# A two-layer attention recommender: feed-forward products and scores on the four 64x64 quarters of TensorE, scaled tokens brought by transpositions

### Which function is being tuned?

```python
seq = (item_emb[input_ids] + pos_emb[None]) * mask
for i in range(2):
    q = _layernorm(seq, ln1_g[i], ln1_b[i])
    Q, K, V = q @ Wq[i] + bq[i], seq @ Wk[i] + bk[i], seq @ Wv[i] + bv[i]
    scores = Q @ K.T / 8            # keys whose tokens sum to 0, and later keys, get NEG
    attn = softmax(scores) * query_mask
    x = attn @ V + q
    x = res = _layernorm(x, ln2_g[i], ln2_b[i])
    x = relu(x @ W1[i] + b1[i]) @ W2[i] + b2[i]
    seq = (x + res) * mask
return _layernorm(seq, lnf_g, lnf_b)[:, -1, :] @ out_item_emb.T      # [2048, 25000]
```

### What was edited?

- `quarters` replaces the two feed-forward loops: it waits for both lanes, then issues four products of 64x64 weights by 512 columns. Rows of half `ab` of lane `v` go to the output half `ab ^ v`, so that lane 1's halves change places in the first product and change back in the second.
- `scores` takes both lanes at once, with the same placement, so lane 1's score bank has its halves swapped; the call for lane 1 moves ahead of points e and f. The selector `ksel` of lane 1, the query flags `qrow` (through `qtok`, one column group wider) and the index into `PT` of lane 1 follow the swap.
- The scaled tokens `QT` reach the bank of weights times values by `transpose` in place of a product with the identity, two tiles at a time, each pair followed by its four products of weights times values.

```diff
@@ -139,7 +139,8 @@
         sz = {k: sb("sz_" + k, [P, LANES, 2, TILES]) for k in
               ("sum", "diff", "m2", "rho", "tmp", "rstd")}
         st = {k: sb("st_" + k, [P, LANES, TILES]) for k in
-              ("max", "den", "rden", "rq", "qs", "qsr", "qtok", "qrow")}
+              ("max", "den", "rden", "rq", "qs", "qsr", "qrow")}
+        qtok = sb("st_qtok", [P, LANES + 1, TILES])
         kflag = [sb(f"kflag{g}", [P, LANES, 32]) for g in GR]
         kflagT = [sb(f"kflagT{g}", [P, P], BF16) for g in GR]
         XLM = sb("XLM", [P, D])
@@ -372,8 +373,14 @@
                 dve.wait_ge(const_in, 16)
                 at = 0
                 for name, tile in CW:
-                    if name != "ident":
-                        nc.vector.tensor_copy(tile[:], cstage[:, at:at + tile.shape[1]]).then_inc(const_set, 1)
+                    here = cstage[:, at:at + tile.shape[1]]
+                    if name == "ksel":
+                        nc.vector.tensor_copy(tile[0:32], here[0:32]).then_inc(const_set, 1)
+                        for ab in range(2):
+                            nc.vector.tensor_copy(tile[32:64].rearrange("p (x a i) -> p a x i", a=2, i=S)[:, ab],
+                                                  here[32:64].rearrange("p (x a i) -> p a x i", a=2, i=S)[:, 1 - ab]).then_inc(const_set, 1)
+                    elif name != "ident":
+                        nc.vector.tensor_copy(tile[:], here).then_inc(const_set, 1)
                     at += tile.shape[1]
             def weights(step):
                 bv = row0[:, 2, :]
@@ -421,7 +428,7 @@
             engine.wait_ge(loaded, 16 * LOADS)
             engine.wait_ge(cleared, CLEARED_ALL)
             engine.wait_ge(set_act, SET_ACT)
-            engine.wait_ge(const_set, len(CW) - 1)
+            engine.wait_ge(const_set, len(CW) - 1 + 2)
             engine.wait_ge(set_dve, SET_DVE)
             engine.wait_ge(idflag_made, 1)
         def sequence_made(engine, n, u):
@@ -565,15 +572,14 @@
             if second is not None:
                 for v, u in lanes2:
                     pe.wait_ge(act_g[g2], AL[g2].at(n2, "pT", v))
-                    for x in range(PAIRS):
-                        nc.tensor.matmul(pl[u][:, x * P:(x + 1) * P], QT[u][:, x * P:(x + 1) * P], ident[:],
-                                         start=(x == 0), stop=False, skip_group_check=True)
                     for t in range(TILES):
+                        if t % 2 == 0:
+                            nc.tensor.transpose(pl[u][:, t * D:(t + 2) * D], QT[u][:, t * S:(t + 2) * S], ident[:])
                         for s in range(2):
                             h = slice(64 * s, 64 * s + 64)
-                            m = nc.tensor.matmul(pl[u][h, t * D:(t + 1) * D], PT[v][h, t * S:(t + 1) * S],
+                            m = nc.tensor.matmul(pl[u][h, t * D:(t + 1) * D], PT[v][h, (t ^ v) * S:(t ^ v) * S + S],
                                                  VG[h, u].rearrange("p x f -> p (x f)")[:, t * D:(t + 1) * D],
-                                                 start=False, stop=(t == TILES - 1), skip_group_check=True)
+                                                 start=False, stop=(t % 2 == 1), skip_group_check=True)
                     m.then_inc(pe_g[g2], 1)
             multiply(pe, point("b"))
             if first is not None:
@@ -605,6 +611,16 @@
                 pe.wait_ge(act_row, AR.at(done, "a2T"))
                 nc.tensor.matmul(pr[:, P:P + D], rT[:], wv2[:], start=True, stop=True).then_inc(pe_row, 1)
             multiply(pe, point("d"))
+            def quarters(ready, w, of):
+                for v, u in lanes2:
+                    pe.wait_ge(act_g[g2], AL[g2].at(n2, ready, v))
+                for ab in range(2):
+                    h = slice(64 * ab, 64 * ab + 64)
+                    for v, u in lanes2:
+                        to = 64 * (ab ^ v)
+                        m = nc.tensor.matmul(pl[u][to:to + 64, :], bd[w][h, h], of[u][h, :], start=True, stop=True, skip_group_check=True)
+                        if ab == 1:
+                            m.then_inc(pe_g[g2], 1)
             def values(v, u):
                 pe.wait_ge(act_g[g], AL[g].at(n, "g", v))
                 nc.tensor.matmul(pl[u][:], ones_b[:], bv3[:], start=True, stop=False, skip_group_check=True)
@@ -620,23 +636,27 @@
                         m = nc.tensor.matmul(pm[:, at:at + 2], KT[u][:, x * P:(x + 1) * P], bdg[:],
                                              start=True, stop=True, skip_group_check=True)
                 m.then_inc(pe_g[g], 1)
-            def scores(v, u):
-                pe.wait_ge(act_g[g], AL[g].at(n, "v", v))
-                nc.tensor.matmul(pl[u][:], maskid[:], later[:], start=True, stop=False, skip_group_check=True)
-                for x in range(PAIRS):
-                    nc.tensor.matmul(pl[u][:, x * P:(x + 1) * P], ksel[32 * v:32 * v + TILES, x * P:(x + 1) * P],
-                                     kflagT[g][32 * v:32 * v + TILES, :], start=False, stop=False, skip_group_check=True)
+            def scores():
+                for v, u in lanes:
+                    pe.wait_ge(act_g[g], AL[g].at(n, "v", v))
+                    nc.tensor.matmul(pl[u][:], maskid[:], later[:], start=True, stop=False, skip_group_check=True)
+                    for x in range(PAIRS):
+                        nc.tensor.matmul(pl[u][:, x * P:(x + 1) * P], ksel[32 * v:32 * v + TILES, x * P:(x + 1) * P],
+                                         kflagT[g][32 * v:32 * v + TILES, :], start=False, stop=False, skip_group_check=True)
                 for k in range(TILES):
                     for ab in range(2):
                         h = slice(64 * ab, 64 * ab + 64)
-                        m = nc.tensor.matmul(pl[u][h, k * S:(k + 1) * S], G[v][h, k * S:(k + 1) * S], KT[u][h, k * S:(k + 1) * S],
-                                             start=False, stop=(k == TILES - 1), skip_group_check=True)
-                m.then_inc(pe_g[g], 1)
+                        for v, u in lanes:
+                            to = 64 * (ab ^ v)
+                            m = nc.tensor.matmul(pl[u][to:to + 64, k * S:(k + 1) * S], G[v][h, k * S:(k + 1) * S], KT[u][h, k * S:(k + 1) * S],
+                                                 start=False, stop=(k == TILES - 1), skip_group_check=True)
+                            if (k, ab) == (TILES - 1, 1):
+                                m.then_inc(pe_g[g], 1)
             if first is not None:
                 values(*lanes[0])
                 values(*lanes[1])
                 query_sums()
-                scores(*lanes[0])
+                scores()
             table_pe(pe, table[1])
             multiply(pe, point("e"))
             if rows is not None:
@@ -644,8 +664,6 @@
                 if first is not None:
                     pe.wait_ge(dve_g[g], DL[g].at(n, "qs"))
                 nc.tensor.transpose(pm[0:D, AT_T:AT_T + P], Q2[:], ident[:]).then_inc(pe_row, 1)
-            if first is not None:
-                scores(*lanes[1])
             multiply(pe, point("f"))
             if rows is not None:
                 pe.wait_ge(act_row, AR.at(rows, "qT"))
@@ -668,16 +686,12 @@
                 nc.tensor.matmul(pr[:], rsel[:], flag2[:], start=False, stop=False, skip_group_check=True)
                 nc.tensor.matmul(pr[:], maskid[:], other[:], start=False, stop=True, skip_group_check=True).then_inc(pe_row, 1)
             if second is not None:
-                for v, u in lanes2:
-                    pe.wait_ge(act_g[g2], AL[g2].at(n2, "yT", v))
-                    nc.tensor.matmul(pl[u][:], bd["w1"][:], QT[u][:], start=True, stop=True).then_inc(pe_g[g2], 1)
+                quarters("yT", "w1", QT)
             if done is not None:
                 end_pe(pe, done, "h")
             multiply(pe, point("h"))
             if second is not None:
-                for v, u in lanes2:
-                    pe.wait_ge(act_g[g2], AL[g2].at(n2, "hT", v))
-                    nc.tensor.matmul(pl[u][:], bd["w2"][:], KT[u][:], start=True, stop=True).then_inc(pe_g[g2], 1)
+                quarters("hT", "w2", KT)
             if second is not None:
                 for v, u in lanes2:
                     pe.wait_ge(dve_g[g2], DL[g2].at(n2, "seq2", v))
@@ -743,8 +757,11 @@
                 act.wait_ge(dve_g[g], DL[g].at(n, "qtok"))
                 mine = slice(g * WIDE, (g + 1) * WIDE)
                 for s in range(2):
-                    for ab in range(2):
-                        nc.scalar.activation(st["qrow"][64 * ab:64 * ab + 64, mine, s::2], st["qtok"][64 * s:64 * s + 64, mine, ab::2],
+                    flags = qtok[64 * s:64 * s + 64].rearrange("p u t -> p (u t)")
+                    at = g * WIDE * TILES
+                    for r, (lo, step) in enumerate(((at, TILES + 1), (at + 1, TILES - 1))):
+                        nc.scalar.activation(st["qrow"][64 * r:64 * r + 64, mine, s::2],
```

(3 more changed lines are left out.)

### What does the profiler show before the change?

The page is one execution under the profiler, slowest core; times in us unless marked ns, Lnnn a source line. Parts: engine busy times, 40 slices in busy tenths (PEclk is TensorE's granted clock), DMA queues, the critical chain, the costliest instruction groups (busy, mean ns, idle before and its releaser), DMA issues.

```text
span 425.2 us, 7713 instructions; the slowest of 8 cores (417.5 to 425.2 us)
## 1 busy us (share of the span) xinstructions
PE 304.2 (72%) x2702; PEld 195.7 (46%) x2722; DVE 249.8 (59%) x1053; ACT 169.0 (40%) x334; POOL 230.0 (54%) x412
## 2 busy tenths in 40 slices
PE   0014295698698599899779979979997966786750
PEld 0013264575575476487366447646643622132210
DVE  7351416558667684897887685578765253524440
ACT  1003144235335342523533743563574334346340
POOL 3888888888888888888888788400000000000000
PEclk9998569599998896899988989999998988888685
DMA  5127203011100000000002533522143361387587
GB/s 147 24 63 249 53 5 103 11 50 54 50 10 14 6 5 4 5 6 6 4 5 55 129 86 88 150 64 58 50 114 81 98 193 48 88 267 218 150 264 246
DMA packets 17500, 35.35 MB, mean 83 GB/s; under 512 B 7312, under 2 KB 9601, under 8 KB 17334
## 3 DMA queue, kind: packets, MB, share of 16 engines
q1 hardware_dynamic: 11296, 26.32, 22.0%
q10 hardware_dynamic: 2070, 7.52, 5.2%
q0 software_dynamic: 4096, 1.03, 1.7%
HBM read 12.42 MB, written 25.60 MB: 89 GB/s over the span
## 4 chain that ended last, share of the span: by engine, by line
PE 40%; POOL 28%; DVE 15%; issue 6%; ACT 5%; DMA 2%; SPq 1%; POOLq 0%; DVEq 0%
POOL s_tokens L1088 17%; PE po L510 7%; POOL s_tokens L1096 6%; POOL s_tokens L1098 5%; PE pl L433 4%; ACT s_outs L524 3%; PE pl L510 3%; PE pr L561 2%; PE pl L603 2%; PE pl L632 2%; PE pl L612 2%; PE pl L569 2%; PE pl L574 2%; PE pm L620 2%; PE pl L680 1%
## 5 line engine op out<-in xcount | busy, mean ns | idle before, releaser
L1088 POOL DMA_INDIRECT s_tokens<-in_item_emb,s_idx_all x128 | 137.7, 1076 | 26.7 <-DVE s_tokens L362 6.1
L524 ACT ACTIVATE s_outs<-po 128x500 f32<-128x500 f32 (+1 forms) x57 | 31.5, 605 | 57.1 <-PE po L510 55.9
L1096 POOL TENSOR_TENSOR s_tokens<-s_tokens,s_pos 128x64 f32<-128x64 f32 x128 | 46.6, 364 | 3.6
L1098 POOL TENSOR_TENSOR s_tokens<-s_tokens,s_kept_all 128x64 f32<-128x64 f32 x128 | 42.3, 330 | 10.0
L433 PE MATMUL pl<-s_ident,s_work 128*128 128x128 f32 x192 | 31.8, 313 | 16.0 <-DVE s_work L859 6.4
L510 PE MATMUL po<-s_embT,s_hid 64*64 64x500 f32 (+1 forms) x248 | 37.1, 656 | 0.9 <-DVE s_hid L488 0.8
L433 PEld LDWEIGHTS pl<-s_ident,s_work 128*128 128x128 f32 x192 | 24.2, 158 | 26.8 <-issue 11.3
L835 DVE BATCH_NORM_STATS2 s_bn<-s_tokens 128x6 f32<-128x64 f32 x128 | 17.5, 210 | 29.2 <-POOL s_tokens L1098 29.2
L300 PE MATMUL po<-s_ident,s_outs 128*128 128x128 f32 (+1 forms) x100 | 19.6, 360 | 9.2 <-DMA s_outs<-in_out_emb 8.4
L718 ACT ACTIVATE s_work<-pl,s_col 128x512 f32<-128x512 f32 x16 | 11.8, 777 | 35.7 <-PE pl L433 35.6
L433 PE MATMUL pl<-s_ident,s_tokens 128*128 128x128 f32 x64 | 11.3, 319 | 20.2 <-POOL s_tokens L1098 20.2
(11 more groups left out here) (228 smaller groups left out, 618.7 us busy)
## 6 DMA issues: line engine op xcount, KB each, us to landing
out_scores<-s_outs SPq DMA_DIRECT2D x96, 250.0 KB, 3.5
s_outs<-in_out_emb ACTq DMA_DIRECT2D x12, 512.0 KB, 4.4
s_tokens<-in_item_emb,s_idx_all POOLq DMA_INDIRECT x128, 2.5
s_S<-in_const ACTq DMA_DIRECT2D x1, 1025.0 KB, 7.7
out_scores<-s_outs SPq DMA_DIRECT2D x8, 125.0 KB, 2.3
s_work<-in_ids SPq DMA_DIRECT2D x16, 4.0 KB
s_last_i<-in_ids SPq DMA_DIRECT2D x8, 0.1 KB
s_outs<-in_out_emb ACTq DMA_DIRECT2D x1, 106.0 KB
```

What stands on the lines that cost most here:

```text
L524: m = nc.scalar.activation(to, banks[b + odd][:, 0:w], ACT.Copy)
L1088: nc.gpsimd.indirect_dma_start(out=tokens[:, q, t, :], out_offset=None, in_=item_emb, in_offset=bass.IndirectOffsetOnAxis(ap=idx_all[:, i: ...
L1096: nc.gpsimd.tensor_tensor(here, here, pos[:].unsqueeze(1).broadcast_to([P, PER, D]), ALU.add).then_inc(pos_added, 1)
L1098: nc.gpsimd.tensor_tensor(here, here, bc(kept_all[:, j * PER:(j + 1) * PER]), ALU.mult).then_inc(seq_made, 1)
```

### How long did it take before?

| | us |
|---|---|
| median of 3 runs (lowest to highest) | 426.45 (425.57 to 426.82) |
| the profiled execution's own time | 427.24 |
| its span on the slowest core | 425.2 |
| TensorE products busy / weight loads busy | 304.2 / 195.7 |
| VectorE / GpSimd / ScalarE busy | 249.8 / 230.0 / 169.0 |
| L632, products of the scores, 512 instructions | 20.1 |
| L673 and L680, feed-forward products, 32 instructions each | 17.3 and 17.6 |
| L569, tokens turned into the bank, 128 instructions | 18.8 |
| chain that ended last: TensorE / GpSimd / VectorE / ScalarE | 40% / 28% / 15% / 5% |

### Did it help?

The edit cost 3.1% of the run time.

| | before | changed |
|---|---|---|
| median | 426.19 us | 439.51 us |
| lowest to highest of 4 runs | 425.57 to 426.82 | 439.33 to 442.24 |
| profiled execution: slowest core | 425.2 us | 437.6 us |
| mean of the eight cores' spans | 421.6 us | 434.2 us |
| mean granted TensorE clock | 0.894 | 0.828 |

The changed kernel is slower: ratio 1.0311, 95% interval 1.0290 to 1.0332. The time lies outside the predicted range.

The account below looks back on a forecast made before the run. GpSimd's gathers were taken to bound the kernel until about 138 us, then TensorE in program order, with ScalarE and VectorE between. Terms: 7.2 + 2.5 - 1 - 1 = 7.7 us faster, 418.7 us, range 412 to 425 us.

Parts of the forecast that it names:

- 0.6 us saved per product, 7.2 us in all: Feed-forward products on quarters: 0.85 us less each, part lost to waiting for both copies; 0.6 us times two, six halves.
- the strongest way to the other side: Scores no faster, joint waits cost 8.4 of 10.2 us saved, switching 0.4 us per half: about 428 us; chance of slower 0.07.
- A transposition is no cheaper than a product with the identity: Scaled tokens into the bank: eight instructions take 1.09 us either way, so no saving was counted.
- Mixing full-width and quarter work costs 0.1 to 0.2 us per half: TensorE alternating between full-width and quarter instructions: a possible loss, 1 us in all.
- Weight loads bind the scores at 26 ns: Scores on four quarters: loads, not the 17 ns products, set the pace; 0.5 us saved per half, 2.5 us over five.
- moving them early costs nothing: Lane 1's scores, issued early: no cost, as VectorE reads them much later.
- What is removed before 138 us is given back to the gathers: Until about 138 us the chain runs through GpSimd's gathers, so TensorE work removed there comes back as waiting.

### Why was the prediction wrong?

The main cause is the joint wait in front of the two feed-forward products, together with the lower clock that comes with it. The old code started lane 0's product as soon as ScalarE had written lane 0's operand, while ScalarE wrote lane 1's. The quarter products of both lanes need both operands, and both results come together. With the scores on four quarters and nothing but this wait added (feed-forward products at full width, tokens brought as before) the kernel took 438.16 us, ratio 1.0255 to the kernel before on its chip; without the wait the ratio was 1.0117. The mean of the eight cores' spans was 432.4 to 434.1 us with the wait, 421.7 to 425.7 us without. The stretch from the feed-forward's first operand copy to its last transposition, summed over the run's eight feed-forwards, grew from 68.7 to 79.4 us: 3.8 us of it were idle time of TensorE, 6.9 us the same instructions taking longer, with 25.6 in place of 8.4 us of the stretch at the lower clock. The other way round, with the feed-forward put back to full width and the scores and transpositions left as changed, the ratio fell from 1.0311 to 1.0140.

Point by point:

- **"0.6 us saved per product, 7.2 us in all": this step failed.** The forecast took 0.85 us off each feed-forward product of two lanes for the quarters and gave 0.25 us back for the wait. The quarter products did run as forecast: 1.09 us in place of 1.98 us. But in the changed kernel the feed-forward stretch became 7.5 us longer over the run (69.1 to 76.6 us), half a microsecond lost per product and not 0.6 us won. Of the 14 us that the quarters should have saved TensorE there (16 times 0.89 us), its busy time fell by 5.9 us only, and its idle time rose by 13.4 us (14.7 to 28.1). The row that showed the wait was read and too lightly used: the two operand copies took 1.43 us together, so the wait for the second is 0.7 us, and the shorter product came on top of a TensorE that was already waiting for ScalarE there (5.6 us of idle time ahead of the second product). Work taken from an engine that waits shortens nothing. The forecast named the full 0.7 us as the strongest way to the other side, and put it aside without a reason. Even that way ended at 428 us; it had no term for the clock.

- **The clock was left out.** The mean granted clock fell from 0.894 to 0.828, from 90 to 146 us of a core's time at 1.2 GHz, 33 us of this rise inside the feed-forward stretches (6.7 to 39.6 us). Unchanged transpositions went from 31.8 to 37.1 us: a group of eight takes 1.09 us at the upper level and 1.97 us at the lower in either kernel, and more groups fell on the lower. Four kernels that differ in the feed-forward alone tie the clock to how it keeps TensorE at work: with full-width products the clock was 0.883, with the joint wait in front of them 0.862, with quarters 0.822; and when each quarter product was issued twice it rose to 0.865. In one half with the joint wait, TensorE stood idle for 2.51 us, and the same product that took 1.98 us in the kernel before took 3.39 us, at a granted clock of 0.60. The Trainium skill, "TensorE: Matmul & The Clock Gate", section "What's actually happening", says that TensorE runs at 1.2 GHz unless its recent activity releases the gate; these traces agree. Against the kernel with the joint wait and full-width products, the one with quarters had a feed-forward stretch only 1.9 us shorter (77.5 against 79.4 us) and, on another chip, no better time of the slowest core (441.20 against 438.16 us).

- **"A transposition is no cheaper than a product with the identity": wrong reading.** The eight instructions in 1.09 us were eight transpositions in one row and only four products in the other, since a float32 product is two instructions and a transposition one. Issued back to back, four transpositions took 0.59 us.

- **"Mixing full-width and quarter work costs 0.1 to 0.2 us per half": the term was too small.** It is 0.77 us (4.40 to 5.17 us per half), and 1.77 us against the same instructions with the transpositions first (3.40 us). The Trainium skill, "TensorEngine Tiling (Array Packing)", section "Key Properties", says that a change of the tiling mode drains TensorE; the traces agree, with 0.64 us for a pair of tiles that takes 0.42 us without alternation. Yet it isn't the main cause: with the tokens brought as before, this stretch was 7 us shorter and the kernel still took 441.20 us (mean of the cores' spans 428.6 to 432.7 us, against 434.1 to 434.9 us of the changed kernel). With all four transpositions of a lane issued ahead of its products, which leaves out a part of the computation, the changed kernel took 431.98 us, ratio 1.0136. How much of the 3.1% is due to the alternation is not settled; with the feed-forward put back, transpositions and new scores gave 1.0140 and new scores alone 1.0117, with intervals that overlap.

- **"Weight loads bind the scores at 26 ns": wrong, and the gain did not arrive.** The score products ran at 17 ns an instruction, 1.1 us less per half and not 0.5 us. But a kernel with only this part of the change was not faster (1.0117, interval 0.9988 to 1.0246), where 0.7 to 1.4% less was expected. Part of the reason is seen: lane 1's scores had filled the time in which ScalarE emptied the banks of the item products, and in their new place TensorE waits there, 1.06 us in one half, 2.3 us over the run. The statement that moving them early costs nothing failed. The rest of the missing gain is open.

- **"What is removed before 138 us is given back to the gathers": right in kind, too early an end.** The chain of waits of the kernel before has pieces of GpSimd up to 144.77 us, not 138 us. In the changed kernel the fifth half's key product starts 1.3 us later than before (189.6 against 188.3 us), the eighth's 10.7 us later, while TensorE's wait for gathered tokens fell from 20.2 to 12.5 us (slowest cores). The gathers shield the first half of the run from losses as from gains.

### What carries over to other kernels?

Packing two independent tiles into one group of concurrent products joins their dependencies. Before counting the time that TensorE saves, write down for each tile when its operand is ready and who waits for its result: where the engines hand two tiles back and forth, the overlap is worth as much as the faster product. And look at what TensorE will do with the time it wins; if it stands idle there, unchanged work next to it can go to the lower clock. Where the computation allows it, group full-width and quarter work in long stretches.

### What did the runs show of the hardware?

- Score products of 64x64 by 64 columns in float32 run at 17 ns an instruction on four quarters (64 in 1.09 us) and at 34 ns on two (32 in 1.08 us). That is below the 26 ns that loads alone showed (eight in 0.21 us). In the changed kernel's trace four weight loads, one for each quarter, start within 20 ns and take 129 to 135 ns each, so loads to different quarters overlap, and the 0.21 us were for the most part the flight of the last of them.
- One full-width transposition ahead of every eight quarter instructions makes the nine take 0.64 us; with the transpositions grouped they take 0.42 us.
- More work can cost less than its own time: doubled feed-forward quarter products (1.95 in place of 1.09 us, 16 times, 14 us in all) raised the mean granted clock from 0.822 to 0.865, and the time by 3.7 us (medians on two chips) to 6.6 us (mean of the cores' spans).
- The same group of eight float32 transpositions takes 1.09 us at the upper level of the clock and 1.97 us at the lower.
- A wait alone can bring the clock down: with both feed-forward products held back for the second lane's operand and no work changed, the mean clock went from 0.883 to 0.862 (on two chips, with the kernel before at 0.890 to 0.903 on both).
